# Q and k of a pair of heads projected between the scores of the pair ahead, sums turned by transposes, and a feed-forward layer in one block

## The chip, the core and the metric

One core of one Trainium2 chip runs the whole kernel in one launch. The metric is the time on the device in microseconds (us), the median of the runs. TensorE multiplies matrices into PSUM, which has 8 banks of 128 partitions by 512 float32; VectorE and ScalarE read PSUM, GpSimd only SBUF. SyncE starts the transfers. Each engine runs its own instructions in order and waits on semaphores for the others.

## What is computed

A decoder of twelve sublayers (four layers of self-attention, attention to a context, and a feed-forward part) for 4 batches of 512 tokens with 256 features; before each sublayer comes a layer norm, behind it the residual. The change touches five of them. Three go through the same function (L0_xattn, L1_attn, L3_attn: softmax attention with 16 heads of 16), the two others are, cut to what matters:

```python
def _L1_ffn_ref(x, W_fc, ln_w, ln_b, W_proj):
    h = jnp.einsum('btd,hd->bth', x, absmean(W_fc))        # ternary weights, 256 -> 1024
    h = jax.nn.gelu(h, approximate=False)
    h = layernorm(h, ln_w, ln_b)
    return jnp.einsum('bth,dh->btd', h, absmean(W_proj))   # 1024 -> 256

def _L2_xattn_ref(query, key, value, mask, Wq, bq, Wk, bk, Wv, bv, Wo, bo):
    q = (query @ Wq.T + bq).reshape(b, -1, H, DK)          # 16 heads of 64
    k, v = ...                                             # the same, from the context
    scores = jnp.einsum('bhqd,bhkd->bhqk', q, k) / jnp.sqrt(jnp.float32(DK))
    attn = jax.nn.softmax(jnp.where(mask == 0, -1e20, scores), axis=-1)
    return jnp.einsum('bhqk,bhkd->bhqd', attn, v) ... @ Wo.T + bo
```

## The kernel before, in words

Tokens lie in NT = 4 tiles of P = 128 partitions, or, turned, features on partitions and T = 512 tokens side by side. A loop over the 4 batches runs nine sublayers, then the routed experts for all batches, then a loop over the batches runs the last three. A sublayer is one or several *blocks*: in a block each engine has its own program, written out by hand, and the next block begins when all engines have ended this one. There is no planner: the order on each queue is the order of the Python loops. SyncE's queue of a sublayer's first block starts the fetch of the next sublayer's weights (`fetch`).

**softmax_heads** (L559, called at L1046, L1357, L2285; 12 calls in a run). Eight pairs of heads are computed in two forms, scores by rows for the maximum (`row_scores`, L668; VectorE's maximum L799) and by columns for the exp (`col_scores`, L696; ScalarE L891). The values have a column of ones, so p @ v (`weigh`, L715) leaves the sum of a head in the row behind its 16 rows. At the end, for each group of 4 heads: `totals` (L727) brings the sums onto the rows by 4 matmuls with the output as the stationary and 4 columns of a selection (`net.gather`) as the moving operand, VectorE inverts them (L836) and widens them to each partition of a head (L838), `spread_inverse` (L734) turns them by 4 matmuls with the identity, VectorE multiplies (L842), and `project` (L741) adds the group's output. These stand in TensorE's queue between the column scores of the last two pairs. The maxima of a pair are turned by `pe.transpose` (`put`, L683).

**L1_ffn** (L1418) has five blocks: copies of fc and proj into a rounded type, half on ScalarE and half on VectorE (L1434, L1439); up projection and gelu (`products`, L208, L160); statistics of each row (L1468, L1471), 1/std on GpSimd (L1462) and the normalised h (L1474); 32 transposes (L1483), scale and offset on ScalarE (L1490), the rounded high part on VectorE (L1497) and the low part shared by VectorE and GpSimd (L1500, L1506); and `add_output` (L960): output of one tile after another (L978), added to x (L990), with the norm for the next sublayer behind each tile (`behind_tile`, L300) and transposes of it (`turn_rest`, L335). `keep_warm` (L100) puts idle matmuls (L108) in TensorE's queue. `ternary` (L1382) makes the two weights ternary once, before the first batch; they are stored and fetched again in each batch.

**L2_xattn** (L1864) has three blocks. The first projects q and k of all 8 pairs (16 jobs, L1894) with a high part on ScalarE (L1909) and a low part on VectorE (L1920), and the values (8 jobs, L1901, L1926), over all 8 banks. The second (`heads_of_64`, L1703) runs 32 units, a unit being a pair of heads and a tile of queries: `scores` (L1731: 3 terms of high and low parts), maximum and mask on VectorE (L1784), two exps on ScalarE (L1838), `turn` two units later (8 transposes, L1742), copies on VectorE and ScalarE (L1792, L1846), `weigh` seven units later (p @ v, L1753). GpSimd puts 1/sum of a pair on a diagonal (L1825) and `spread` (L1762) multiplies it by ones; VectorE scales (L1806). Banks 0 to 3 hold scores, 4 and 5 transposes, 6 p @ v, 7 the spread. The third is `add_output`.

## Time and profile before

| what | value |
|---|---|
| runs | 3905.13 us median of 3, 3898.87 to 3908.4 |
| the profiled execution | 3904.32 us |
| its span (first to last instruction) | 3902.7 us |
| mean granted clock of TensorE | 0.918 of full |
| instructions | 48749 |

The span lies 1.6 us inside the execution's time. The profile names engines PE (TensorE's matmuls), PEld (its weight loads, which overlap), DVE (VectorE), ACT (ScalarE), POOL (GpSimd) and SP (SyncE). A row of a group has busy time, mean of one, then the idle time of its engine just before such instructions and what ended it. The granted clock is a share of 2.4 GHz, 0.5 being 1.2 GHz.

### The profile page before, as it was taken

The page shows a single profiled execution, that of the slowest core. Times are in us where ns is not written, and L with a number is a line of the kernel's source. Part 1 is how long each engine was busy: PE and PEld are TensorE (multiplying, and loading weights), DVE is VectorE, ACT ScalarE, POOL GpSimd, SP SyncE. Part 2 cuts the span into 40 slices and gives each one's busy share as a digit, 9 for nine tenths or more (in the row PEclk, how much of TensorE's full clock was granted, in tenths as well). Part 3 has the DMA queues.
Part 4 walks back from the last instruction along what each step waited for, and adds up shares of the span by engine and source line. Part 5 has one row for each costly group of instructions (what it writes and reads, how often), then busy time and mean ns, then how long its engine had stood idle before and what let it go on. Part 6 is the DMA issues. An engine that isn't in the chain of part 4 may idle for free. (4 is left out here: it accounts for less than half of the span.)

```text
span 3902.7 us, 48749 instructions
## 1 busy us (share of the span) xinstructions
PE 3237.0 (83%) x18369; PEld 2105.7 (54%) x18369; DVE 1934.9 (50%) x4653; ACT 1235.7 (32%) x2331; POOL 405.2 (10%) x405
## 2 busy tenths in 40 slices
PE   4898799779879878987978897897695889888888
PEld 2475555446554545656444565654693455555555
DVE  3664555466455556635546654563113434343343
ACT  1523235242224433321534242152232214232132
POOL 1010101110010101001110101101102010010100
PEclk9999899889989988999989898997897898998899
DMA  4000100200010010011011001102772110202011
GB/s 174 20 15 23 69 12 1 94 14 14 23 70 11 30 65 14 14 41 51 12 43 53 14 15 41 62 1 84 269 298 99 56 45 1 92 9 89 12 47 51
DMA packets 53209, 209.27 MB, mean 54 GB/s; under 512 B 4976, under 2 KB 37616, under 8 KB 41328
## 3 DMA queue, kind: packets, MB, share of 16 engines
q1 hardware_dynamic: 48128, 198.85, 13.5%
q0 software_dynamic: 1536, 4.20, 0.3%
q8 instruction: 158, 2.59, 0.3%
q10 hardware_dynamic: 3312, 3.02, 0.2%
q14 instruction: 75, 0.61, 0.0%
HBM read 186.89 MB, written 19.16 MB: 53 GB/s over the span
## 5 line engine op out<-in xcount | busy, mean ns | idle before, releaser
L799 DVE TENSOR_REDUCE nmax<-psum 128x1 f32<-128x512 f32 (+3 forms) x768 | 391.6, 551 | 162.0 <-PE psum L673 129.3
L324 POOL TENSOR_TENSOR rstd<-rstd,consts 128x1 f32<-128x1 f32 x160 | 94.4, 597 | 2017.9 <-DVE rstd L285 2017.9
L891 ACT ACTIVATE probs_odd<-psum 128x1024 f32<-128x1024 f32 x192 | 155.6, 810 | 260.7 <-PE psum L701 185.2
L108 PE MATMUL psum<-select 128*128 128x512 f32 x520 | 189.2, 479 | 51.1 <-PEq L120 51.1
L668 PE MATMUL psum<-ks,qs 64*128 64x512 f32 (+3 forms) x768 | 173.9, 447 | 62.6 <-DVE nmax L799 60.9
L1838 ACT ACTIVATE exps<-exps,nmax 128x512 f32<-128x512 f32 x256 | 183.3, 717 | 71.5 <-DVE nmax L1784 71.0
L346 ACT ACTIVATE xc<-psum 128x256 f32<-128x256 f32 x144 | 55.3, 384 | 459.0 <-PE psum L331 458.9
L1784 DVE CUSTOM_DVE_ANT_0 exps<-psum,mrows 128x512 f32<-128x512 f32 x256 | 166.1, 689 | 67.8 <-PE psum L1731 64.7
L891 ACT ACTIVATE probs_even<-psum 128x1024 f32<-128x1024 f32 x192 | 153.6, 811 | 107.6 <-PE psum L701 72.2
L668 PEld LDWEIGHTS psum<-ks,qs 64*128 64x128 f32 x768 | 75.1, 188 | 202.5 <-DVE nmax L799 122.2
L696 PE MATMUL psum<-qs,ks 64*128 64x512 f32 (+3 forms) x768 | 162.6, 415 | 6.8 <-ACT ks L857 5.9
L715 PE MATMUL psum<-probs_odd,v 128*32 128x512 f32 (+3 forms) x768 | 166.3, 512 | 0.0
L715 PE MATMUL psum<-probs_even,v 128*32 128x512 f32 (+3 forms) x768 | 166.3, 512 | 0.0
L108 PEld LDWEIGHTS psum<-select 128*128 128x128 f32 x520 | 104.2, 222 | 71.9 <-issue 56.9
L1742 PE MATMUL psum<-consts,exps 128*128 128x128 f32 x1024 | 138.9, 279 | 4.0 <-DVE arena L1792 1.5
L1742 PEld LDWEIGHTS psum<-consts,exps 128*128 128x128 f32 x1024 | 109.4, 141 | 56.1 <-ACT exps L1838 39.8
L741 PE MATMUL psum<-arena,o 128*128 128x256 f32 x384 | 130.5, 499 | 9.4 <-DVE o L842 9.4
L1753 PE MATMUL psum<-arena,v 128*64 128x512 f32 x512 | 134.8, 608 | 3.6 <-ACT arena L1851 3.2
L475 PE MATMUL psum<-k,q 128*128 128x512 f32 (+3 forms) x192 | 90.7, 635 | 53.7 <-PEq L120 53.7
L1144 PE MATMUL psum<-qkv_high,xc_parts 128*128 128x512 f32 x384 | 129.9, 414 | 0.0
L2364 PE MATMUL psum<-arena,hidden 128*128 128x256 f32 x512 | 119.6, 379 | 0.0
L2352 PE MATMUL psum<-xc,arena 128*128 128x512 f32 x256 | 114.6, 595 | 0.0
(405 smaller groups left out, 6776.9 us busy)
## 6 DMA issues: line engine op xcount, KB each, us to landing
arena<-in_w SPq DMA_DIRECT2D x23, 1028.0 KB, 5.0
arena<-in_w SPq DMA_DIRECT2D x23, 1024.0 KB, 5.4
arena<-in_pack_L_ffn SPq DMA_DIRECT2D x4, 5184.5 KB, 15.0
arena<-in_pack_L_xattn SPq DMA_DIRECT2D x4, 4744.0 KB, 15.2
arena<-in_pack_L_ffn SPq DMA_DIRECT2D x4, 4120.0 KB, 12.7
arena<-in_pack_L_attn SPq DMA_DIRECT2D x5, 2432.0 KB, 8.8
arena<-in_pack_L_attn SPq DMA_DIRECT2D x9, 1280.0 KB, 5.5
arena<-ternary SPq DMA_DIRECT2D x4, 2056.0 KB, 7.8
```

The lines of the kernel that those rows point to most:

```text
L108: pe.matmul(self.psum[:, bank, :], self.select[:, 0, :], self.select[:, 0:BANK // P, :], start=True, stop=True)
L668: mm = pe.matmul(net.psum[:, bank_of(s + j), 0:w], qs[half, p, qt * P:(qt + 1) * P], ks[half, p, 0:w], start=True, stop=not causal)
L696: mm = pe.matmul(net.psum[:, 3 + 2 * (n % 2) + j, lo:T], ks[half, p, kt * P:(kt + 1) * P], qs[half, p, lo:T], start=True, stop=not causal)
L715: mm = pe.matmul(net.psum[u * PITCH:(u + 1) * PITCH, 7, lo:T], v[:, kt, 4 * g + u, :], probs((2 * g + u // 2) * steps + kt)[:, u % 2, lo:T ...
L741: mm = pe.matmul(net.psum[:, 1 + t // 2, t % 2 * D:(t % 2 + 1) * D], o[:, g, t * P:(t + 1) * P], W["wo"][:, g * D:(g + 1) * D], start=g == ...
L799: dve.tensor_reduce(nmax[:, p, qt, n % 2:n % 2 + 1], net.psum[:, bank_of(s), 0:w], AX.X, ALU.max, negate=True).then_inc(row_read, 1)
L891: act.activation(probs(n)[:, :, lo:T], net.psum[:, first:first + 2, lo:T], ACT.Exp, scale=scale).then_inc(probs_done, 1)
L1144: mm = pe.matmul(net.psum[:, 2 * slot(n) + h, :], parts[src][:, c, t * P:(t + 1) * P], w[:, j, at:at + BANK], start=c == 0 and i == 0, sto ...
L1742: mm = pe.transpose(net.psum[:, 4 + j, kt * P:(kt + 1) * P], e[:, m % ring, kt * P:(kt + 1) * P], net.ident)
L1753: mm = pe.matmul(net.psum[half, 6, :], v[:, kt, 2 * p + j, :], turned[p % 2][:, kt, j, :], start=kt == 0, stop=kt == NT - 1, tile_position ...
L1784: dve.tensor_tensor_reduce(e[:, m % ring, :], net.psum[:, 2 * (u % 2) + j, :], mrows[:, u % NT, :], -DK ** -0.5, 1e20, ALU.add, ALU.min, n ...
L1838: act.activation(e[:, m % ring, :], e[:, m % ring, :], ACT.Exp, bias=nmax[:, m % ring:m % ring + 1], scale=-1.0, accum_out=total[:, p % 2, ...
```

## The change

- softmax_heads: the 4 matmuls of `totals` and the 4 of `spread_inverse` become `pe.transpose`; VectorE reads the sums at column HD of each head's 32 columns.
- `ternary`: ln_b, laid on 128 columns, is multiplied by proj (8 matmuls) and the product kept as a new weight "bo" of L1_ffn, which `add_bias` adds to x.
- L1_ffn becomes one block. GpSimd copies a quarter of the weights (proj's first half). Only the mean is taken off h; 1/std is multiplied in at the last add, ln_w in the copies out of PSUM. The first four chunks of tiles 0 and 1 are turned between up projections, those of 2 and 3 behind them. The output is summed chunk by chunk for all four tiles, in banks 4 and 5.
- L2_xattn becomes one block. Only q and k of pair 0 come first; those of pair p + 1 are projected in units 0 and 1 of pair p through bank 7, the values in units 0 to 5 through banks 6 and 7. 1/sum is widened by a GpSimd copy and turned by 4 transposes. The second copy of a transposed tile stands behind the unit's second exp, VectorE's scaling ahead of its copy, the spread ahead of the unit's transposes. The output is summed pair by pair.
- The mask is fetched while L2_attn runs, one sublayer earlier.

The diff, cut to its core:

```diff
                     for t in range(NT):
-                        mm = pe.matmul(net.psum[:, 0, 4 * t:4 * t + 4], o[:, g, t * P:(t + 1) * P], net.gather[:, 0:PITCH:8],
-                                       start=True, stop=True)
+                        mm = pe.transpose(net.psum[:, 0, t * P:(t + 1) * P], o[:, g, t * P:(t + 1) * P], net.ident)
                     mm.then_inc(totals_done, 1)
...
                     for t in range(NT):
-                        mm = pe.matmul(net.psum[:, 0, t * P:(t + 1) * P], wide_inverse[:, t, :, :].rearrange("p h d -> p (h d)"),
-                                       net.ident, start=True, stop=True)
+                        mm = pe.transpose(net.psum[:, 0, t * P:(t + 1) * P], wide_inverse[:, t, :, :].rearrange("p h d -> p (h d)"), net.ident)
                     mm.then_inc(spread_done, 1)
...
-                    dve.reciprocal(inverse[:, g % 2, :, :], net.psum[:, 0, 0:NT * 4].rearrange("p (t h) -> p t h", t=NT)).then_inc(inverse_done, 1)
+                    dve.reciprocal(inverse[:, g % 2, :, :], net.psum[:, 0, :].rearrange("p (t h d) -> p t h d", t=NT, d=PITCH)[:, :, :, HD]).then_inc(inverse_done, 1)
...
+                pe.wait_ge(step, 9)
+                pe.wait_ge(shift_done, 1)
+                for c in range(F // P):
+                    mm = pe.matmul(net.psum[:, 1, 0:D], shift[:, c, :], W["proj"][:, c * D:(c + 1) * D], start=c == 0, stop=c == F // P - 1)
+                mm.then_inc(bias_done, 1)
...
+                dve.tensor_copy(shift[:, :, :], W["ln_b"].unsqueeze(2).broadcast_to([P, F // P, P])).then_inc(shift_done, 1)
+                dve.wait_ge(bias_done, 1)
+                dve.tensor_copy(W["bo"], net.psum[:, 1, 0:D])
...
+            @block.gpsimd
+            def _(pool):
+                pool.tensor_copy(proj[:, 0:F], W["proj"][:, 0:F]).then_inc(proj_done, 1)
+                add_bias(start, pool, bias_done)
+                for t in range(NT):
+                    pool.wait_ge(guarded, t + 1)
+                    pool.tensor_tensor(rstd[:, t:t + 1], rstd[:, t:t + 1], net.minus_half[:, 0:1], ALU.pow).then_inc(rstd_done, 1)
+                roots(norm, pool)
+
...
+                def turn(t, c):
+                    return pe.transpose(turned(c)[:, t * P:(t + 1) * P], h[:, t, c * P:(c + 1) * P], net.ident)
+
+                def turn_early(t):
+                    pe.wait_ge(centred, t + 1)
+                    for c in range(early):
+                        mm = turn(t, c)
+                        if t == NT - 1:
+                            mm.then_inc(turned_done, 1)
+
+                def project(c):
+                    pe.wait_ge(low_done, max(c + 1, 2))
+                    if c == 0:
+                        pe.wait_ge(proj_done, 2)
+                    for t in range(NT):
+                        for part in (high, low):
+                            mm = pe.matmul(output(t), part[:, c, t * P:(t + 1) * P], proj[:, c * D:(c + 1) * D],
+                                           start=c == 0 and t % 2 == 0 and part is high,
+                                           stop=c == chunks - 1 and t % 2 == 1 and part is low, skip_group_check=True)
+                        if c == chunks - 1:
+                            mm.then_inc(out_done, 1)
+
+                for n in range(2 * NT):
+                    up(n)
+                    if n in (5, 7):
+                        turn_early(n // 2 - 2)
+                turn_early(NT - 2)
+                turn_early(NT - 1)
+                for c in range(early, chunks):
+                    for t in range(NT):
+                        mm = turn(t, c)
+                    mm.then_inc(turned_done, 1)
+                for c in range(chunks):
+                    project(c)
+                turn_rest(norm, pe, 0)
...
+                act.activation(fc[:, 0:F], W["fc"][:, 0:F], ACT.Copy).then_inc(fc_first, 1)
+                for n in range(2 * NT):
+                    t, half = divmod(n, 2)
+                    act.wait_ge(up_done, n + 1)
+                    act.activation(h[:, t, half * BANK:(half + 1) * BANK], net.psum[:, n % 4, :], ACT.Gelu).then_inc(gelu_done, 1)
+                for c in range(chunks):
+                    act.wait_ge(turned_done, c + 1)
+                    act.activation(high[:, c, :], turned(c), ACT.Copy, scale=W["ln_w"][:, c:c + 1]).then_inc(high_done, 1)
+                copy_turned(norm, act)
 
...
+                dve.tensor_copy(fc[:, F:], W["fc"][:, F:]).then_inc(fc_second, 1)
+                dve.tensor_copy(proj[:, F:], W["proj"][:, F:]).then_inc(proj_done, 1)
                 for t in range(NT):
                     for half in range(2):
+                        dve.wait_ge(gelu_done, 2 * t + half + 1)
...
+                    dve.wait_ge(mv_done, t + 1)
+                    dve.tensor_scalar(h[:, t, :], h[:, t, :], mv[:, t, 0:1], None, ALU.subtract).then_inc(centred, 1)
+                    dve.tensor_scalar(rstd[:, t:t + 1], mv[:, t, 1:2], LN_EPS, None, ALU.add).then_inc(guarded, 1)
...
+                    dve.scalar_tensor_tensor(out=low[:, c, :], in0=turned(c), scalar=W["ln_w"][:, c:c + 1], in1=high[:, c, :].bitcast(F32),
+                                             op0=ALU.mult, op1=ALU.subtract).then_inc(low_done, 1)
...
+                    dve.scalar_tensor_tensor(out=x[:, t, :], in0=output(t), scalar=rstd[:, t:t + 1], in1=x[:, t, :],
+                                             op0=ALU.mult, op1=ALU.add).then_inc(added, 1)
+                    behind_tile(norm, dve, t, added)
...
+    value_jobs = {0: [(0, 0, 6)], 1: [(1, 0, 6)], 2: [(2, 0, 6), (3, 0, 7)], 3: [(0, 1, 6), (1, 1, 7)], 4: [(2, 1, 6)], 5: [(3, 1, 6)]}
...
+    def projects(u):
+        p = u // NT + 1
+        return (p, u % NT) if u % NT < 2 and p < pairs else None
...
+                def job(p, is_k):
+                    if p:
+                        pe.wait_ge(low_done, 2 * p + is_k)
+                    if p == 1 or p == 2:
+                        pe.wait_ge(value_read, values_before(NT * (p - 1) + is_k))
+                    if p >= 4:
+                        pe.wait_ge(o_done, p - 3)
+                    w, src = (W["wk"], cc) if is_k else (W["wq"], xc)
+                    for c in range(NC):
+                        mm = pe.matmul(net.psum[:, 6 if is_k and p == 0 else 7, :], w[:, c * F + p * P:c * F + (p + 1) * P], src[:, c, :],
+                                       start=c == 0, stop=c == NC - 1)
+                    mm.then_inc(job_done, 1)
...
                 def spread(p):
-                    pe.wait_ge(diagonal_done, p + 1)
+                    pe.wait_ge(widened, p + 1)
+                    pe.wait_ge(low_done, min(2 * (p + 4), 2 * pairs))
                     if p:
                         pe.wait_ge(o_done, p)
-                    for j, half in enumerate(halves):
-                        mm = pe.matmul(net.psum[half, 7, :], net.ones_pp[:, 0:DK], diagonal[:, j, :, :].rearrange("p t n -> p (t n)"),
-                                       start=True, stop=True, tile_position=(0, half.start))
+                    for t in range(NT):
+                        mm = pe.transpose(net.psum[:, 7, t * P:(t + 1) * P], wide[:, t, :, :].rearrange("p j d -> p (j d)"), net.ident)
                     mm.then_inc(spread_done, 1)
...
+                def project(c):
+                    pe.wait_ge(o_done, c + 1)
+                    if c == 0:
+                        pe.wait_ge(max_done, 2 * units)
+                    for t in range(NT):
+                        mm = pe.matmul(output(t), oc[:, c, t * P:(t + 1) * P], W["wo"][:, c * D:(c + 1) * D],
+                                       start=c == 0 and t % 2 == 0, stop=c == pairs - 1 and t % 2 == 1, skip_group_check=True)
+                        if c == pairs - 1:
+                            mm.then_inc(out_done, 1)
+
+                for is_k in range(2):
+                    job(0, is_k)
                 for u in range(units + late):
                     if u < units:
                         scores(u)
+                        if projects(u):
+                            job(*projects(u))
+                        for i, (t, h, bank) in enumerate(value_jobs.get(u, ())):
+                            values(t, h, bank, values_before(u))
+                    if u >= late and (u - late) % NT == NT - 1:
+                        spread((u - late) // NT)
                     if 0 <= u - lag < units:
                         turn(u - lag)
                     if u >= late:
-                        if (u - late) % NT == NT - 1:
-                            spread((u - late) // NT)
                         weigh(u - late)
+                for c in range(pairs):
+                    project(c)
+                turn_rest(norm, pe, 0)
...
+                dve.wait_ge(mask_loaded, 16)
+                dve.tensor_scalar(mrows[:, :, :], raw_mask, 0, MASKED, ALU.is_equal, ALU.mult).then_inc(mask_done, 1)
+                for is_k in range(2):
+                    low(0, is_k)
                 for u in range(units + late):
                     if u < units:
                         maxima(u)
+                        if projects(u):
+                            low(*projects(u))
+                        for i, (t, h, bank) in enumerate(value_jobs.get(u, ())):
+                            values(values_before(u) + i, t, h, bank)
+                    if u > late and (u - late) % NT == 0:
+                        scale((u - late) // NT - 1)
                     if 0 <= u - lag < units:
                         copy_first(u - lag)
                         if (u - lag) % NT == NT - 1:
                             invert((u - lag) // NT)
-                    if u > late and (u - late) % NT == 0:
-                        scale((u - late) // NT - 1)
                 scale(pairs - 1)
+                dve.wait_ge(bias_done, 1)
+                for t in range(NT):
+                    dve.wait_ge(out_done, t // 2 * 2 + 2)
+                    dve.tensor_tensor(x[:, t, :], x[:, t, :], output(t), ALU.add).then_inc(added, 1)
+                    behind_tile(norm, dve, t, added)
...
-                    pool.tensor_tensor(diagonal[:, :, :, :].rearrange("p j t n -> p (j t) n"),
-                                       net.ident.unsqueeze(1).broadcast_to([P, 2 * NT, P]),
-                                       inverse[:, p % 2, :, :].rearrange("p j t -> p (j t)").unsqueeze(2).broadcast_to([P, 2 * NT, P]),
-                                       ALU.mult).then_inc(diagonal_done, 1)
+                    pool.tensor_copy(wide[:, :, :, :].rearrange("p t j d -> p (t j) d"),
+                                     inverse[:, p % 2, :, :].rearrange("p t j -> p (t j)").unsqueeze(2).broadcast_to([P, 2 * NT, DK]))\
+                        .then_inc(widened, 1)
+                roots(norm, pool)
...
                     if u < units:
                         exp(u, 0)
+                        if projects(u):
+                            high(*projects(u))
+                        exp(u, 1)
                     if 0 <= u - lag < units:
                         copy_second(u - lag)
-                    if u < units:
-                        exp(u, 1)
                     if u >= late and (u - late) % NT == NT - 1:
                         copy_out((u - late) // NT)
...
-                    if name == "L2_xattn":
+                    if name == "L2_attn":
...
```

## Rows read from the trace of the kernel before

**Rows 1.** The page's part 1, busy time of each engine over the whole span.
```profile
PE 3237.0 (83%) x18369; PEld 2105.7 (54%) x18369; DVE 1934.9 (50%) x4653; ACT 1235.7 (32%) x2331; POOL 405.2 (10%) x405
```

**Rows 2.** Busy time by stretch, batch 0: length, engines in order, granted clock, DMA share, GB/s.
```profile
407.60:456.00 48.40, 27.72 (x145) 24.35 (x145) 24.05 (x50) 15.38 (x23) 8.99 (x10) 0.79 0.11 39
522.80:565.30 42.50, 41.44 (x96) 18.17 (x97) 18.60 (x25) 11.02 (x17) 2.35 (x1) 1.00 0.08 25
565.30:670.30 105.00, 100.72 (x608) 52.53 (x609) 68.83 (x184) 68.97 (x169) 15.17 (x8) 1.00 0.00 1
670.30:688.40 18.10, 17.18 (x80) 14.20 (x80) 5.37 (x20) 1.54 (x4) 2.36 (x4) 1.00 0.00 0
```

**Rows 3.** The softmax heads' sums, by line: busy, mean ns, idle before.
```profile
L734 PE MATMUL psum<-consts,wide_inverse 128*128 128x128 f32 x384 | 66.5, 326 | 14.0 <-DVE wide_inverse L838 14.0
...
L683 PE MATMUL psum<-consts,spread 128*128 128x128 f32 x384 | 62.0, 284 | 0.9
...
L727 PE MATMUL psum<-consts,o 128*128 128x4 f32 x384 | 56.5, 270 | 17.9 <-ACT o L867 9.0 <-DVE qs L815 4.7 <-DVE o L842 4.1
```

**Rows 4.** Timeline of TensorE, the last group of L0_xattn in batch 0.
```profile
177.97 2.08 PE L734 MATMUL psum<-consts,wide_inverse 128*128 128x128 f32 x8 [0.81 <-DVE wide_inverse L838]
180.83 3.64 PE L741 MATMUL psum<-arena,o 128*128 128x256 f32 x8 [0.78 <-DVE o L842]
```

**Rows 5.** Busy time by stretch, inside L1_ffn of batch 0.
```profile
423.12:429.67 6.55, 0.00 (x0) 0.02 (x1) 4.78 (x11) 0.00 (x0) 1.27 (x2) 0.50 0.00 0
429.95:433.36 3.41, 3.41 (x18) 3.41 (x17) 1.32 (x2) 2.33 (x3) 1.24 (x1) 0.50 0.02 5
433.40:435.30 1.90, 1.75 (x16) 1.51 (x14) 1.83 (x5) 1.90 (x3) 0.48 (x1) 1.00 0.00 0
```

**Rows 6.** Timeline of TensorE, L1_ffn of batch 0.
```profile
409.91 8.90 PE L208 MATMUL psum<-fc,xc_parts 128*128 128x512 f32 x32 [3.45 <-PEq L120]
429.68 5.48 PE L1483 MATMUL psum<-consts,h 128*128 128x128 f32 x32 [10.87 <-PEq L120]
```

**Rows 7.** Timeline of VectorE, L1_ffn of batch 0.
```profile
419.75 4.85 DVE L1468 BATCH_NORM_STATS2 stats<-h 128x6 f32<-128x512 f32 x8 [10.82 <-PEq L120]
...
426.39 2.98 DVE L1474 TENSOR_SCALAR h<-h,mean_var,rstd 128x1024 f32<-128x1024 f32 x4 [1.48 <-POOL rstd L1462]
```

**Rows 8.** Timeline of TensorE, L1_ffn's down projection, first, 25th and 37th matmul.
```profile
441.72 0.55 PE L978 MATMUL psum<-proj,hc_high 128*128 128x256 f32 x1 [6.57 <-PEq L120]
...
446.98 0.30 PE L978 MATMUL psum<-proj,hc_high 128*128 128x256 f32 x1
...
448.43 0.28 PE L978 MATMUL psum<-proj,hc_high 128*128 128x256 f32 x1
```

**Rows 9.** Groups by line: high and low parts in L2_xattn's first block.
```profile
L1920 DVE SCALAR_TENSOR_TENSOR q_low<-psum,arena,q_high 128x512 fp32r<-128x512 f32 x32 | 24.0, 750 | 39.6 <-ACT q_high L1909 39.6
...
L1909 ACT ACTIVATE q_high<-psum,arena 128x512 fp32r<-128x512 f32 x32 | 22.0, 687 | 38.0 <-PE psum L1894 38.0
```

**Rows 10.** Timeline of all engines, the tail of L1_attn in batch 0.
```profile
363.45 0.42 DVE L847 TENSOR_TENSOR x<-x,psum 128x256 f32<-128x256 f32 x1 [2.17 <-PE psum L741]
...
370.33 1.10 PE L208 MATMUL psum<-xc,arena 128*128 128x512 f32 x2 [0.73 <-PEq L120]
```

**Rows 11.** Timeline of TensorE, one pair of heads of L2_xattn's second block.
```profile
612.34 0.50 PE L1731 MATMUL psum<-k_high,q_high 64*128 64x512 f32 x2
...
614.25 1.08 PE L1762 MATMUL psum<-arena,consts 128*64 128x512 f32 x4
...
622.16 0.50 PE L1731 MATMUL psum<-k_high,q_high 64*128 64x512 f32 x2
...
625.08 0.50 PE L1731 MATMUL psum<-k_high,q_high 64*128 64x512 f32 x2
```

**Rows 12.** Timeline of all engines, the tail of L2_xattn in batch 0.
```profile
684.39 0.42 DVE L990 TENSOR_TENSOR x<-x,psum 128x256 f32<-128x256 f32 x1 [2.20 <-PE psum L978]
...
688.44 0.43 DVE L1964 CUSTOM_DVE_ANT_0 sq<-xn 128x256 f32<-128x256 f32 x1 [1.42 <-PEq L120]
```

239 lines of the change are left out of this document (104 added, 135 removed), and 1 row of the table WIDTHS.

## The prediction

> **What bounds the kernel now.** First the shares: TensorE is busy for 3237 of the span's 3902.7 us, VectorE for 1935, ScalarE for 1236 [rows 1]. An average over twelve sublayers doesn't say which engine a change must shorten, so next I read the stretches that the diff touches [rows 2], in batch 0; the other three batches repeat them. L1_ffn takes 48.40 us with TensorE busy for 27.72 of them at a granted clock of 0.79: there no engine is the bound, the order of the work is. L2_xattn takes 42.50 + 105.00 + 18.10 = 165.6 us with TensorE busy for 41.44 + 100.72 + 17.18 = 159.3 at full clock: TensorE is the bound, and only TensorE's work or its gaps can give time. In the softmax heads (12 calls, 4 groups each) the sums of a group (L727) and their spread (L734) cost 56.5 and 66.5 us of TensorE, and the idle time before them is only 17.9 and 14.0 us over 48 groups each [rows 3]: the tail of a call is a full TensorE queue, broken by short chains over VectorE.
>
> **Part A, softmax heads: sums and spread by transposes.** A group of 4 float32 matmuls leaves 8 matmul records, two for each [rows 4]; the 4 transposes of L683 (x384 for 96 groups) leave one each [rows 3]. By group: L727 56.5/48 = 1.18 us, L734 66.5/48 = 1.39, four transposes 62.0/96 = 0.65. So 1.18 + 1.39 - 2 x 0.65 = 1.27 us less for each of 48 groups, 61 us. L683 ran at full clock; the last spread of each call runs at 1.2 GHz (2.08 us for one group [rows 4]), and there four transposes would cost about 0.4 more than 0.65 (16 to 18 transposes filled 3.41 us at that clock [rows 5]): 12 x 0.4 = 5 back, 56. VectorE reads 16 columns with a stride instead of side by side, at no cost: the count is the same. What is late next is the exp that the p @ v of the same tile needs: I take 8 us off for it. **Gain 48**, bounds 25 (only the sums' part, (1.18 - 0.65) x 48) and 57.
>
> Here a mechanism speaks against the change: fewer busy cycles, and the clock may fall earlier. The row first: in L1_ffn TensorE did nothing from 423.12 to 429.67 at clock 0.50, then nothing but transposes from 429.95 to 433.36, still at 0.50, and from 433.40 the clock was 1.00 [rows 5]. Transposes lifted it. The Trainium skill ("TensorE: Matmul & The Clock Gate", Part 4: PE-mode transpose) says that the full clock does not engage for them, as they aren't counted as busy in the same way. By that rule the sum would lose what the second rival costs; the trace contradicts the rule, so I go by the row.
>
> **Part B, L1_ffn in one block**, counted from its start at 407.6, and compared with the next sublayer's start at 456.0 [rows 2].
> - Up projection: starts 1.0 us earlier, since it waits for fc's two half copies and not for all four and a block's end, 408.9 for 409.91 [rows 6]. VectorE's copy now runs beside GpSimd's copy of proj; a cast can be stretched (bound: +0.8 us, once). TensorE's 32 matmuls took 8.90 us [rows 6]; end about 418.5 with two tiles' first transposes in between.
> - Statistics and centring: before, 4.85 us of statistics began only at 419.75 and the normalised h was ready at 426.39 + 2.98 = 429.4 [rows 7]. Now each tile has 4.85/4 + 2.98/4 + about 0.5 of small steps and waits = 2.5 to 2.7 us, starting behind the first gelu at about 411.3 but for the first tile waiting until 413.1 for its second half: 413.1 + 0.7 + 1.3 for the rest of tile 0, then 3 x 2.6 = 422.8. The power for 1/std leaves the path: rstd is applied in the last add.
> - Transposes: 20 are left behind tile 3; at 1.2 GHz 0.21 each, at full clock 0.11: end at 425.2 to 427.0; I take 426.5. TensorE is nearly idle from 418.5 to 422.8, as it was from 418.8 [rows 6], so the low clock that followed there stays.
> - High and low part: before, one value on ScalarE, a cast on VectorE and a subtraction shared with GpSimd filled the time from the transposes at 429.68 to the projection at 441.72 [rows 6, 8]. Now one ScalarE copy with a scale (0.69, as L1909) and one VectorE step (0.75, as L1920) [rows 9] for each of 8 chunks, in step with each other: last one about 430. The work is hidden beside the down projection.
> - Down projection: 64 matmuls, chunk by chunk, each chunk 8. The pitch was 5.26/24 = 0.22 us at low and 1.45/12 = 0.12 at full clock [rows 8]. Behind 20 transposes I take full clock: 64 x 0.12 = 7.7, end 434.4; at low clock for half of it 3 more.
> - End: the outputs of all tiles come in the last chunk, so the adds and norms no longer hide. The same form of end, in L1_attn, took 370.33 - 363.45 = 6.9 us from first add to next sublayer [rows 10]: first add 433.9, next sublayer 440.8, plus 0.7 for semaphores that the sum forgets: 441.5.
> That is 14.5 us less for each of 4 batches, **gain 58**. Bounds for a batch: 11 (a stretched cast 0.8, low clock for half of the projection 3) and 16.5 (no drop of the clock at all).
> The bias is now the projected ln_b, added on GpSimd (2.35 us, the one GpSimd instruction of the second stretch in [rows 2]) beside the up projection; VectorE waits for it only ahead of the last adds, so it costs nothing.
>
> **Part C, L2_xattn in one block.** TensorE's work is kept: 96 matmul records of projections (41.44 us [rows 2], 0.43 each), 32 units of scores, transposes and p @ v at 625.08 - 622.16 = 2.92 us [rows 11], and the output projection. A pair took 625.08 - 612.34 = 12.74, of which 4 x 2.92 = 11.68 are units; the other 1.06 is the spread at 614.25, less a wait of some 0.15. Four transposes in its place: 0.55, so 0.5 for a pair with the wait, 4.0 for a batch.
> Gaps: the first units of the second block are without p @ v and ran behind VectorE and ScalarE; 105.00 less 8 x 12.74 = 101.9 is 3.1 us, now filled with projections; two block ends, 1.0 and about 1.6. Costs: the first scores wait for k's high and low part, 0.69 + 0.75 + 0.2 = 1.7 [rows 9]; the end is 6.9 us behind the first add instead of 688.44 - 684.39 = 4.1 behind the last [rows 12] with the first add 0.85 before the last matmul's end: 2.0 more. Around 14 jobs and 8 spreads the switches between kinds of matmul cost about 0.1 each: 2.0.
> 4.0 + 3.1 + 2.6 - 1.7 - 2.0 - 2.0 = 4.0; I take 3.5, as the order of ScalarE (second copy behind the second exp) and of VectorE (scale ahead of the first copy) can each hold a transpose by 0.1. **Gain 14** over four batches. Bounds: -18 (a quarter of a us lost in each of 128 units) and +26 (no switches, no held transposes).
> Is a job's chain covered? q or k of a pair goes through bank 7, ScalarE 0.69, VectorE 0.75; behind the job TensorE has transposes and p @ v (2.0) and the next scores (0.9), longer than the 1.7 of the chain. VectorE had 68.83/8 = 8.6 us of work a pair, ScalarE 68.97/8 = 8.6 [rows 2]; with the parts of q and k they come to 10.1 and 10.0, of a pair's 15.6 on TensorE. The mask's fetch moves one sublayer up on SP's queue, ahead of nothing that waits; its conversion on VectorE, now the first thing in the block, hides under the first two jobs.
>
> **Part D, once.** Eight matmuls on float32 weights behind ternary's last step, in series with everything: 4 of this width took 3.64 us at low clock [rows 4], so 7.3, and some in full clock: 6, plus two copies and their waits: **cost 7.5**, bounds 5 and 10.
>
> **The sum.** 48 + 58 + 14 - 7.5 = 112.5 us, against the profiled execution's own 3904.32 (span 3902.7, 1.6 around it): 3791.8. The median of the runs shown, 3905.13, is 0.8 above it: 3792. A measurement of this kernel tells about 0.3%, 12 us, from no change.
>
> **Rivals.**
> 1. L2_xattn gives nothing or loses: the in-order queue stops at bank 7 or at a copy for 0.5 us in each of 32 units, in place of a gain of 14. For it: VectorE and ScalarE get 2 us more per job unit. Against: the cover above. For four batches 4 x 16 = 64. Time 3792 + 14 + 64 = 3870. Chance 0.12.
> 2. Transposes don't hold the clock. A group's projection at low clock took 3.64 us [rows 4]; half of it, 1.8, would be added to each of three middle groups, 5.4, with their p @ v about 6 us a call, 72; in L1_ffn 64 x 0.10 for the projection and 20 x 0.10, 8.4 a batch, 34. Time 3898. Against: [rows 5]. Chance 0.06. This is the rule of the skill's page above.
> 3. Slower: the low clock in L2_xattn. Its place is the joined block, where TensorE had 1.00 throughout [rows 2]. If the waits of jobs leave it idle often enough for the clock to fall over a third of the block's 139 us, that third takes twice its time, 46 us a batch, 185 in all: 3977. It decides from 28 us a batch, a fifth of the block. For it: jobs wait for a bank that two engines must clear. Against: the same units ran there at full clock. Chance 0.03.
> 4. More gain: the tails give their full 57 and L1_ffn 16.5 a batch, L2_xattn 7: 3765. Chance 0.15.
> 5. The change doesn't do what it says, the transposes leave two records each: part A 0, time 3840. Against: L683. Chance 0.02.
> My forecast has the rest, 0.62: 3765 to 3820 on its own. The range for 8 in 10 is 3748 to 3848, which leaves out rivals 1 (its worse half), 2 and 3. Faster by over 0.3% is all but rivals 2 and 3: 0.91; within 0.3% is rival 2: 0.06; slower is rival 3: 0.03.
>
> **What would show it.** Right: L727 and L734 with 192 records each instead of 384, near 0.65 us a group; L1_ffn 33.9 us long; L2_xattn about 162 us long with TensorE busy above 95%; 7.5 us more before the first layernorm. Wrong: a granted clock of 0.5 in more of the tails or in L2_xattn, idle time of TensorE before the scores or the transposes of L2_xattn, or a down projection of L1_ffn at a pitch of 0.22.

## The result, and the profile after

The changed kernel takes 3759.1 us (median of 4 runs, 3757.9 to 3762.3), the kernel before 3904.6 in the same comparison: ratio 0.963, 95% interval 0.9613 to 0.9647. That is 146 us less, where 113 were forecast: 33 us below the forecast of 3792, inside its range, and nearest to the fourth rival (3765). The profiled execution took 3759.34 us, span 3757.4. Times of kernels below are medians; lengths of stretches, busy times and clock times are those of each kernel's one profiled execution, which can lie up to 9 us from its median.

Part 1 of the page, against [rows 1]: TensorE has 96 us less of work, GpSimd 38 and VectorE 7 less, ScalarE what it had.

```profile
PE 3141.2 (84%) x18001; PEld 2015.7 (54%) x18001; DVE 1927.6 (51%) x4655; ACT 1236.3 (33%) x2327; POOL 367.4 (10%) x405
```

Busy time by stretch, batch 0, against [rows 2] (columns as there): L1_ffn, L2_attn, L2_xattn up to its output projection, and the rest of L2_xattn.

```profile
403.00:433.62 30.62, 23.67 (x144) 19.60 (x145) 21.90 (x50) 13.41 (x22) 8.75 (x10) 0.95 0.16 61
433.62:503.09 69.47, 60.33 (x488) 43.11 (x489) 38.08 (x88) 11.82 (x19) 10.28 (x12) 0.92 0.22 86
503.09:647.03 143.94, 140.28 (x705) 70.97 (x705) 87.19 (x208) 81.19 (x184) 8.13 (x9) 1.00 0.00 1
647.03:667.20 20.17, 17.43 (x82) 14.15 (x80) 5.78 (x22) 2.14 (x5) 2.36 (x4) 1.00 0.00 0
```

L1_ffn went from 48.40 to 30.62 us, and its granted clock from 0.79 to 0.95. L2_xattn went from 165.6 to 164.1. L2_attn, unedited but for the mask's fetch that now runs beside it, is 2.7 us longer, at 0.92.

The softmax heads by line, against [rows 3]: first of the kernel before the one line that matters now and was not shown, the output projection of these calls, then the four lines of after.

```profile
L741 PE MATMUL psum<-arena,o 128*128 128x256 f32 x384 | 130.5, 499 | 9.4 <-DVE o L842 9.4
```

```profile
L739 PE MATMUL psum<-arena,o 128*128 128x256 f32 x384 | 104.9, 421 | 9.4 <-DVE o L840 9.4
...
L683 PE MATMUL psum<-consts,spread 128*128 128x128 f32 x384 | 62.1, 284 | 0.9
...
L733 PE MATMUL psum<-consts,wide_inverse 128*128 128x128 f32 x192 | 31.8, 288 | 14.3 <-DVE wide_inverse L836 14.3
...
L727 PE MATMUL psum<-consts,o 128*128 128x128 f32 x192 | 31.2, 286 | 19.4 <-ACT o L865 9.0 <-DVE o L840 5.7 <-DVE qs L813 4.8
```

The edited steps went from 56.5 + 66.5 to 31.2 + 31.8 us, 60.0 less, with 192 records each. The projection's 384 matmuls, untouched, went from 130.5 to 104.9, 25.6 less: the same work, at a mean of 421 ns for 499. The last group of L0_xattn in batch 0 shows how, against [rows 4]: its projection took 3.64 us there (the records 0.43 us apart, as at the low clock) and 1.99 here (0.22 apart, as at the full clock).

```profile
181.04 0.65 PE L727 MATMUL psum<-consts,o 128*128 128x128 f32 x4 [0.72 <-ACT o L865]
182.51 0.66 PE L733 MATMUL psum<-consts,wide_inverse 128*128 128x128 f32 x4 [0.81 <-DVE wide_inverse L836]
183.95 1.99 PE L739 MATMUL psum<-arena,o 128*128 128x256 f32 x8 [0.78 <-DVE o L840]
```

Adding up stretches of both traces over all calls gives the balance: softmax calls 1255.1 to 1170.7 us (-84.4), L1_ffn 193.6 to 121.5 (-72.1), L2_xattn 662.5 to 656.5 (-6.0), the stretch before the first layernorm 49.2 to 56.9 (+7.7), L2_attn 267.3 to 275.1 (+7.8), everything else +2. By the trace's clock records TensorE stood at 1.2 GHz for 643 us of the span before and for 514 after.

### The profile page after: what moved, and what is told of

It is laid out like the page before. It is cut to its first block and busy times, and to the rows that moved or that the text cites. A ratio compares the mean times of both kernels' runs of the same rounds, so it can differ in the third digit from the quotient of the medians.

```text
span 3757.4 us, 47855 instructions
## 1 busy us (share of the span) xinstructions
PE 3141.2 (84%) x18001; PEld 2015.7 (54%) x18001; DVE 1927.6 (51%) x4655; ACT 1236.3 (33%) x2327; POOL 367.4 (10%) x405
## 5 line engine op out<-in xcount | busy, mean ns | idle before, releaser
L2438 PE MATMUL psum<-xc,arena 128*128 128x512 f32 x256 | 114.6, 595 | 0.0
L739 PE MATMUL psum<-arena,o 128*128 128x256 f32 x384 | 104.9, 421 | 9.4 <-DVE o L840 9.4
L750 PE MATMUL psum<-xc,arena 128*128 128x512 f32 x224 | 99.6, 596 | 11.4 <-PEq L120 11.4
## 6 DMA issues: line engine op xcount, KB each, us to landing
arena<-in_pack_L_ffn SPq DMA_DIRECT2D x4, 5184.5 KB, 15.2
```

The costliest lines, as they stand in the source:

```text
L2438: mm = pe.matmul(net.psum[:, n % depth, :], W["down"][:, at:at + P], xc[:, c, :], start=c == 0, stop=c == NC - 1)
```

## Experiments: the parts one by one

Two questions were open: whether the parts add up, and why the softmax calls gave 84 us where their upper bound was 57.

**Part A alone** (the edits of L727, L734 and the strided reciprocal; nothing else).

> Part A alone: both sums' steps of the softmax heads by transposes, L1_ffn, L2_xattn and ternary as before. In the profile of the whole change the twelve softmax calls are 84 us shorter, where I had forecast 48 with 57 as the upper bound. Theory 1 (the clock): the surplus is time at the full clock that the tails won because TensorE's work in them is cut shorter by shorter steps, so it belongs to this part alone: 3904 - 84 = 3820, and the time at the low clock falls by about 60 to 100 us against before. Theory 2 (place): part A alone gives what the step count gives, 48 to 55, and the rest comes from the calls being shifted against the clock by the other parts: 3849 to 3857.

Measured: 3819.5 us, ratio 0.9785 (0.9763 to 0.9808), 85.5 less. The surplus belongs to part A; theory 2 (place) is out. Theory 1 said more than that, namely why; the run with each transpose issued twice, below, tests it. The time at 1.2 GHz in the twelve calls fell from 191 to 98 us.

**Parts B and D alone, and part C alone.**

> Part B and part D alone (L1_ffn in one block, its bias projected once in ternary), the rest as before. From the stages of the whole change: L1_ffn 72 less, L2_attn 8 more (its start at the low clock), ternary 7.7 more, sum 56 less: 3848. If the centring and the transposes at full clock depend on the other parts, the forecast's own 58 - 7.5 = 50 comes out: 3854.

Measured: 3853.8, ratio 0.9868 (0.9849 to 0.9886), 51 less. L1_ffn alone gave 193.6 - 123.5 = 70.1 in the profiled run; 7.8 of it went to the first stretch, 7.1 to L0_xattn (one call of 109.4 us among three of 102), 4.6 to L3_xattn and 2.7 to L2_attn. Nothing was edited in the last three. So the second expectation (3854) came out in its number, but not for its reason: L1_ffn gave 70 and not 58.

> Part C alone (L2_xattn in one block). From the stage of the whole change: 6 less, 3898. By my forecast for this part: 14 less, 3890. By the first rival: 64 more, 3968. TensorE busy 157 to 158 of 164 us, and the tail from the first add to the next sublayer 6.9 us.

Measured: 3893.3, ratio 0.9971 (0.9954 to 0.9988), 11.6 less with an uncertainty of some 7. That doesn't tell its two first expectations (3898 and 3890) apart. L2_xattn was 656.4 us, 6.1 less; the rest is outside it: the unedited L0_xattn is 8 us shorter here, where it was 7 longer in the run with parts B and D. Shifts of that size come and go in stretches that nobody touched. The first rival (3968) is out. The three parts sum to 85.5 + 51.2 + 11.6 = 148, the whole to 146: within the uncertainty they add up.

**Each transpose issued twice.** The diff against part A alone, at both steps:

```diff
-                        mm = pe.transpose(net.psum[:, 0, t * P:(t + 1) * P], ...)
+                        for _ in range(2):
+                            mm = pe.transpose(net.psum[:, 0, t * P:(t + 1) * P], ...)
```

> Part A with every transpose of the two steps issued twice, the second over the first, so that TensorE is busy about as long in them (8 records a group, 1.3 us) as with the float32 matmuls of before (1.18 and 1.39). If the surplus comes from the chains being short (TensorE spends less, so the whole tail is tighter), it is lost here: 3896 to 3904, and the low clock lies where it lay before. If it comes from what is issued (transposes hold the clock, float32 matmuls on few columns don't), the low clock stays away as in the run with each transpose once, and the time is that run's plus 48 x 1.3 = 62 us.

Measured: 3872.0, ratio 0.991 (0.9893 to 0.9927): 33 less than before, though TensorE has as many records in these steps as before. It is 53 more than part A alone, where the expectation reckoned 62. Timeline of TensorE in this kernel, last group of L1_attn in batch 0:

```profile
352.41 1.09 PE L728 MATMUL psum<-consts,o 128*128 128x128 f32 x8 [0.81 <-ACT o L867]
354.32 1.09 PE L735 MATMUL psum<-consts,wide_inverse 128*128 128x128 f32 x8 [0.81 <-DVE wide_inverse L838]
356.19 1.99 PE L741 MATMUL psum<-arena,o 128*128 128x256 f32 x8 [0.78 <-DVE o L842]
```

The same group of the kernel before, with the same three waits of 0.8 us:

```profile
356.62 1.06 PE L727 MATMUL psum<-consts,o 128*128 128x4 f32 x8 [0.81 <-ACT o L867]
358.49 2.08 PE L734 MATMUL psum<-consts,wide_inverse 128*128 128x128 f32 x8 [0.81 <-DVE wide_inverse L838]
361.34 3.78 PE L741 MATMUL psum<-arena,o 128*128 128x256 f32 x8 [0.78 <-DVE o L842]
```

Neither a shorter tail nor less work explains the surplus, then: the waits are the same and the time of the sums nearly so, and still the projection takes 1.99 instead of 3.78. What differs is what TensorE was given. How much it was given counts too: the changed kernel, with each transpose once, has the low clock in this very group, after the same waits.

```profile
356.75 3.78 PE L739 MATMUL psum<-arena,o 128*128 128x256 f32 x8 [0.78 <-DVE o L840]
```

Of the 12 last groups of the calls, all 12 projections took over 3 us before, 5 in part A alone, 6 in the changed kernel and none here. The Trainium skill ("TensorE: Matmul & The Clock Gate", Part 4: PE-mode transpose) says that transposes don't engage the full clock; by that rule this kernel would gain nothing from the clock and take the 3896 to 3904 us of the first expectation. The trace disagrees: the projection's mean here is 386 ns, lower than in the kernel before (499), and no group's projection in it took over 3 us.

**One half at a time.** Only L727 by transposes, and only L734.

> Only the sums of a group (L727) by transposes, their spread (L734) as before. Busy time of TensorE says 56.5 - 31.7 = 25 us less: 3880. The whole of part A gave 85 us, 26 more than the two busy times together (25 and 35), and with its transposes issued twice it still gave 33. Theory N: the low clock came from the narrow matmuls of the sums (4 columns each), so this half has the surplus: 25 + 26 = 51 less, 3854, and the low clock in the twelve calls falls from 191 us to near the 98 of part A. Theory B: the surplus belongs to both halves or to the tail's length: 3868 or more.

> Only the spread (L734) by transposes, the sums (L727) as narrow matmuls as before. Busy time says 66.5 - 31.8 = 35 us less: 3870. Theory N (the narrow matmuls of the sums bring the low clock): nothing beyond that, 3870, and the low clock in the twelve calls stays near 191 us. Theory B (both halves, or the tail's length): 3857 or less.

Measured: sums alone 3854.0 (ratio 0.9869, 0.9842 to 0.9896), spread alone 3891.4 (0.9955, 0.9937 to 0.9973). The sums' half, which saves the less work (25 us), brings 51; the other, of which 35 were expected, saves 29 in its own line (66.5 to 37.1, in part still at the low clock) and brings 14. In the profiled execution its twelve calls are 33 shorter (1255.1 to 1221.8) and other stretches 13 longer; how much of that is due to the edit is not shown. Theory N (the narrow matmuls of the sums bring the low clock) was met to the microsecond for the sums, and missed for the spread (3870) by 21; theory B (3868 or more for the sums, 3857 or less for the spread) missed both.

**Matmuls as before, but wide.** The decisive one for theory N: no transposes at all, only the 4-column form gone (VectorE's reciprocal reads with the stride of the changed kernel).

```diff
-                        mm = pe.matmul(net.psum[:, 0, 4 * t:4 * t + 4], o[:, g, t * P:(t + 1) * P], net.gather[:, 0:PITCH:8],
+                        mm = pe.matmul(net.psum[:, 0, t * P:(t + 1) * P], o[:, g, t * P:(t + 1) * P], net.ident,
                                        start=True, stop=True)
```

> The kernel before, with one edit: the sums of a group (L727) stay float32 matmuls, two records each, but against the whole identity, 128 columns instead of 4, and VectorE reads every 32nd column. At full clock a group then costs 1.16 us, as L734, for 1.03 to 1.06: 48 x 0.12 = 6 us more work on TensorE. Theory N (the narrow matmuls bring the low clock): the low clock in the twelve calls falls from 191 us to about 80, as with transposes, and the time is 3905 - 26 + 6 = 3885. Theory T (it must be transposes): 3905 to 3915, the low clock as before.

Measured: 3876.0, ratio 0.9927 (0.9909 to 0.9944), 29 less though no matmul fewer is issued, and 9 below theory N's 3885. Theory T (it must be transposes) is out. The `sum` lines of the busy-time view over the twelve calls (length, then busy time of each engine) and the projection's line, for the kernel before, then this one:

```profile
sum 1255.10, PE 1105.55 PEld 644.82 DVE 668.70 ACT 521.00 POOL 82.08; mean PE 92.13 PEld 53.73 DVE 55.72 ACT 43.42 POOL 6.84
```

```profile
sum 1217.90, PE 1063.18 PEld 610.67 DVE 668.48 ACT 520.61 POOL 82.11; mean PE 88.60 PEld 50.89 DVE 55.71 ACT 43.38 POOL 6.84
```

```profile
L741 PE MATMUL psum<-arena,o 128*128 128x256 f32 x384 | 102.8, 415 | 9.4 <-DVE o L842 9.4
...
L734 PE MATMUL psum<-consts,wide_inverse 128*128 128x128 f32 x384 | 56.6, 292 | 14.2 <-DVE wide_inverse L838 14.2
...
L727 PE MATMUL psum<-consts,o 128*128 128x128 f32 x384 | 54.9, 286 | 19.4 <-ACT o L867 9.0 <-DVE o L842 5.7 <-DVE qs L815 4.7
```

L734, whose code is that of before, went from 66.5 to 56.6 us, and the projection from 130.5 to 102.8. All kernels side by side. Length and TensorE's busy time are the `sum` lines of each, the mean is that of the projection's line. A group's projection is 8 records; it takes 1.9 to 2.0 us at full clock and 3.6 or more at the low one, and "slow groups" counts those over 3 us. The last two columns add up the clock records inside the calls and in the whole span:

```
kernel        median  profiled  12 calls  TensorE busy  a projection matmul  slow groups of 48  at 1.2 GHz: calls, span
before        3905    3904      1255.1    1105.6        499 ns               20                 191, 643    4-column sums
spread alone  3891    3884      1221.8    1073.7        506 ns               21                 164, 634    4-column sums
wide sums     3876    3867      1217.9    1063.2        415 ns                6                  85, 559
A, twice      3872    3875      1207.5    1046.4        386 ns                0                  65, 555
sums alone    3854    3848      1189.2    1035.0        409 ns                5                  79, 554
A alone       3819    3821      1174.3    1019.5        420 ns                7                  98, 575
```

The two kernels with the 4-column sums have 164 and 191 us at 1.2 GHz in the calls, the four without them 65 to 98, whether transposes or matmuls took their place. (The runs with only B or only C, also with those sums, have 205 and 178, and 21 and 17 slow groups.) In the whole span it is 626 to 643 us with the 4-column sums and 554 to 575 without, so the low clock didn't just move out of the calls. Theory N stands. Widths between 4 and 128 columns were not tried.

## Experiments: the ends of the joined blocks

**L1_ffn's end.** Eight matmuls on constants, `net.keep_warm(pe, 8, bank=3)`, between its last projection and `turn_rest`.

> The whole change, and eight more matmuls on constants in L1_ffn between the last projection and the first transposes of the norm, where TensorE is idle from 426.5 to 428.8. In the whole change the clock fell from 430.8 to 437.6, and L2_attn became 2.7 us longer in three of four batches than in the kernel before. If that idle time is the cause, L2_attn is back at 66.8 and the time is 3751; if not, 3759.

Measured: 3748.1, ratio 0.9598 (0.9569 to 0.9626). Timeline of TensorE in the changed kernel, from the last projection on, and then in this one:

```profile
425.89 0.63 PE L108 MATMUL psum<-select 128*128 128x512 f32 x2
428.84 0.44 PE L331 MATMUL psum<-consts,xn 128*128 128x128 f32 x2 [2.32 <-DVE xn L291]
```

```profile
425.06 2.46 PE L108 MATMUL psum<-select 128*128 128x512 f32 x10
428.01 0.44 PE L331 MATMUL psum<-consts,xn 128*128 128x128 f32 x2 [0.50 <-DVE xn L291]
```

The wait of 2.32 us is down to 0.50. L1_ffn and L2_attn of batch 0 have these rows in this kernel:

```profile
402.00:431.70 29.70, 24.66 (x152) 20.57 (x152) 21.90 (x50) 13.42 (x22) 8.73 (x10) 1.00 0.17 63
```

```profile
431.90:498.70 66.80, 57.57 (x488) 41.57 (x488) 37.97 (x88) 11.68 (x19) 10.28 (x12) 0.97 0.23 90
```

L2_attn is back at 66.8 us in all four batches, with the mask's fetch still in it, so its 7.8 us were the idle wait at the end of L1_ffn, as the expectation said. The wait's price is not fixed: with parts B and D alone the same wait cost L2_attn 2.7 us in all. In the profiled execution L3_attn is 8 us shorter too, and other stretches longer; that was not forecast. The times' ranges don't overlap (3744.2 to 3757.5 here, 3757.9 to 3762.3 for the change), but the intervals of the ratios do, a little; about 11 us are likely, not certain.

**The softmax tails filled too.** Three such matmuls ahead of the sums, the spread and the projection of the last group, and eight ahead of the norm's first transposes.

> The whole change, and matmuls on constants (written to a free bank, read by nobody) where TensorE waits in the last group of each softmax call: three ahead of the sums, of the spread and of the projection, eight ahead of the first transposes of the norm. In the whole change TensorE waits 0.8 us three times there (352.97 to 356.75 in L1_attn), the clock falls at 355.7 and the last projection takes 3.78 us instead of 1.9. If idle time in the tail is what brings the fall, the low clock goes from L1_attn's tail (4 x 1.9 us at least) and from the calls of L3_attn, and the time is 3745 to 3750. If the fall comes whatever TensorE does there, the time is 3759 or, with the extra matmuls in the way, up to 3765.

Measured: 3767.0, ratio 0.9641 (0.9613 to 0.9669): no gain, where 3745 to 3750 was expected if idle time brings the fall. L1_attn of batch 0 stays at full clock, but L1_ffn behind it no longer does:

```profile
276.20:366.30 90.10, 82.85 (x706) 49.81 (x706) 48.99 (x124) 39.32 (x64) 4.29 (x7) 1.00 0.04 16
```

```profile
403.60:435.40 31.80, 25.25 (x144) 20.71 (x144) 21.88 (x50) 13.36 (x22) 8.70 (x10) 0.90 0.16 59
```

Three of four L1_attn calls are 1.0 to 1.1 us shorter; all four L1_ffn are 1.2 to 2.5 us longer (121.5 to 127.7 in sum). Time at 1.2 GHz went from 92 to 61 us in the softmax calls and from 9 to 26 in L1_ffn. What brings it back there was not tried by itself. Part of the missing gain is in the calls themselves: the twelve are only 2.3 us shorter in sum (1170.7 to 1168.4), with 36 us more of TensorE's time for the added matmuls.

**L2_xattn's output tile by tile**, in four banks:

```diff
-                for c in range(pairs):
-                    project(c)
+                for t in range(NT):
+                    project(t)
```

> The whole change, with L2_xattn's output projection tile by tile (outputs in four banks) instead of chunk by chunk. In the whole change the end from the last matmul's end, 661.1, to the next sublayer at 667.2 takes 6.1 us; tile by tile in the kernel before it took 4.1 from the last add. If the end of the block is what part C paid for its join, 2 us a batch come back: 3751. If the last pair's scaling now holds the first tile, nothing: 3759.

Measured: 3763.0, ratio 0.963 (0.9613 to 0.9647), no gain, though the step itself does what was expected. The `sum` lines over the four L2_xattn and then over the four last softmax calls (L3_attn), of the changed kernel:

```profile
sum 656.50, PE 630.79 PEld 340.52 DVE 371.90 ACT 333.35 POOL 41.98; mean PE 157.70 PEld 85.13 DVE 92.97 ACT 83.34 POOL 10.50
...
sum 416.90, PE 363.03 PEld 210.15 DVE 219.56 ACT 162.50 POOL 38.80; mean PE 90.76 PEld 52.54 DVE 54.89 ACT 40.63 POOL 9.70
```

and of this one:

```profile
sum 648.70, PE 629.91 PEld 341.25 DVE 372.97 ACT 333.17 POOL 41.89; mean PE 157.48 PEld 85.31 DVE 93.24 ACT 83.29 POOL 10.47
...
sum 422.20, PE 372.15 PEld 214.93 DVE 219.80 ACT 162.37 POOL 38.70; mean PE 93.04 PEld 53.73 DVE 54.95 ACT 40.59 POOL 9.68
```

L2_xattn is 7.8 us shorter, 2.0 a batch; L3_attn is 5.3 longer with 9 us more of TensorE's time for the same instructions, L2_attn 2.6 and the small steps between batches 4.3. The low clock fell elsewhere than in the changed kernel: 68 us of it in L3_attn instead of 44, and 548 in the span instead of 514.

**All together.** `best` has the tile-by-tile output, L1_ffn's last two chunks tiles 0 and 1 first, and L1_ffn's eight extra matmuls; `best_warm` has the softmax tails filled as well.

> The whole change with three edits: L2_xattn's output tile by tile, the last two chunks of L1_ffn's down projection tiles 0 and 1 first, and eight matmuls on constants ahead of the first transposes of L1_ffn's norm. 3759 - 8 (L2_xattn's end) - 11 (L2_attn at full clock, as measured) - 3 (0.7 us for each L1_ffn) = 3737. Where the clock's falls come back elsewhere: 3748.

> The same with the matmuls on constants in the last group of the softmax calls too. Alone these moved the low clock from the calls' tails (91 to 61 us) into the start of L1_ffn (9 to 26 us) and gained nothing. If it comes back there again: within 5 us of the run without them. If L1_ffn keeps its clock this time, 10 less.

Measured: 3751.4 (ratio 0.9597, 0.958 to 0.9614) and 3740.1 (0.9583, 0.9562 to 0.9604; 3735 to 3751). The second is the fastest kernel here: its interval lies below that of the change (0.9613 to 0.9647), some 19 us by the medians. Its span has 442 us at 1.2 GHz instead of 514, and its twelve calls are at

```profile
sum 1163.00, PE 1046.86 PEld 583.53 DVE 668.18 ACT 520.45 POOL 82.14; mean PE 87.24 PEld 48.63 DVE 55.68 ACT 43.37 POOL 6.85
```

against 1170.7 for the change. `best` came out near the worse of its two expectations (3748): L1_ffn 4.5 and L2_xattn 7.9 shorter than in the change, as reckoned, and 5.8 given back in L0_xattn and 5.9 in the norms ahead of L3_attn. `best_warm` gained the 10 us of its second expectation, but not where that put them: L1_ffn did go to the low clock (14 us, 122.0 long in sum), and the gain over `best` is in L3_attn (418.4 to 406.9), L0_xattn (5.5) and the norms. The two profiled executions overstate it: that of `best` is the slowest of its four (3758.4), that of `best_warm` the fastest (3735.4).

## Why the prediction was right or wrong, point by point

**Part A: sign and step right, size wrong** (48, bounds 25 to 57; measured 85.5 alone, 84.4 within the whole). The cost of a group was right: 0.65 and 0.66 us, 192 records, 60.0 saved where 61 was counted. What failed is the step that has the last spread of each call run at 1.2 GHz and takes 12 x 0.4 = 5 back for it, and nothing for the projections behind. The low clock was taken as fixed to the place; it hung on what TensorE did ahead of it. With the 4-column sums gone about half of it went (191 to 92 us in the calls), and the projections, which the forecast left out as untouched, gave 25.6 us: 20 of their 48 groups were slow before, 7 after. The 8 us taken off for exps came out as about 5: length less TensorE's busy time in the calls went from 1255.1 - 1105.6 = 149.6 to 1170.7 - 1016.5 = 154.2; that the exps are what TensorE waits for there is not shown. So it was 60 + 26 - 5, and 3 in other lines, against 61 - 5 - 8. (The upper bound of 57 is one more than the 56 of the forecast's own working.)

**Part B: the step was mis-sized by 3.5 us a batch** (14.5 forecast in L1_ffn, 48.40 to 33.9; measured 17.8, to 30.6). TensorE's timeline in the changed kernel:

```profile
404.14 5.77 PE L1475 MATMUL psum<-fc,xc_parts 128*128 128x512 f32 x24 [2.27 <-ACT fc L1516]
...
410.10 2.10 PE L1475 MATMUL psum<-fc,xc_parts 128*128 128x512 f32 x8
...
415.57 2.40 PE L1479 MATMUL psum<-consts,h 128*128 128x128 f32 x20 [1.63 <-DVE h L1537]
418.12 0.39 PE L1494 MATMUL psum<-proj,hidden_high 128*128 128x256 f32 x1 [0.15 <-DVE hidden_low L1541]
```

and VectorE's:

```profile
407.90 0.76 DVE L1537 TENSOR_SCALAR h<-h,mean_var 128x1024 f32<-128x1024 f32 x1
...
412.47 0.75 DVE L1537 TENSOR_SCALAR h<-h,mean_var 128x1024 f32<-128x1024 f32 x1
...
414.76 0.75 DVE L1537 TENSOR_SCALAR h<-h,mean_var 128x1024 f32<-128x1024 f32 x1
...
425.72 0.48 DVE L1547 SCALAR_TENSOR_TENSOR x<-psum,rstd,x 128x256 f32<-128x256 f32 x1 [3.70 <-PE psum L1494]
```

Counted from the block's start, the last tile was centred at 12.5 us (415.5 - 403.0) where 15.2 was forecast: the first tile was 1.8 earlier (408.66 - 403.0 = 5.7 for 415.1 - 407.6 = 7.5), as the up projection stayed at full clock, took 7.87 us instead of 8.90 and let the second gelu start 0.9 us behind the first instead of 1.4; and a tile took 2.29 (414.76 - 412.47) instead of 2.6. The 20 transposes took 2.40 us, since the step failed by which TensorE is nearly idle there and the low clock stays: it waited only 0.65 and 1.63 us there and kept 1.00. The projection ran at a pitch of 0.12, 418.12 to 426.05, as forecast; from first add to next sublayer it was 433.62 - 425.72 = 7.9 (7.6 forecast). The gain in its own stretch lies above the bound of 16.5 a batch, but the join paid 2.0 a batch back in L2_attn, on average, by the idle wait at its end. The forecast ended its count at the next sublayer's start and so missed what that wait does behind it. Net of both, (72.1 - 7.8)/4 = 16.1, within the bounds.

**Part C: right sign, 2 us a batch short** (3.5 forecast, 1.5 measured; 14 and 6 over four batches). The projection of the output began 143.94 us after the block's start instead of 147.50: 3.6 less, where the forecast's steps up to it, as taken, came to 3.5 + 2.0 = 5.5. The end cost 2.07 more (18.10 to 20.17), 2.0 forecast, and the run with tiles gave exactly that back. By line in L2_xattn of batch 0, first before (q and k, then v; the spread last), then after:

```profile
L1894 PE MATMUL psum<-xc,arena 128*128 128x512 f32 x32 | 15.1, 594 | 0.7 <-PEq L120 0.7
L1894 PE MATMUL psum<-cc,arena 128*128 128x512 f32 x32 | 15.0, 592 | 0.0
...
L1901 PE MATMUL psum<-arena,cc 128*128 128x512 f32 x32 | 13.9, 592 | 0.0
...
L1762 PE MATMUL psum<-arena,consts 128*64 128x512 f32 x32 | 8.6, 611 | 0.0
```

```profile
L1803 PE MATMUL psum<-xc,arena 128*128 128x512 f32 x32 | 15.8, 617 | 0.7 <-PEq L120 0.7
L1803 PE MATMUL psum<-cc,arena 128*128 128x512 f32 x32 | 15.7, 614 | 0.0
L1813 PE MATMUL psum<-arena,cc 128*128 128x512 f32 x32 | 14.9, 598 | 0.0
...
L1859 PE MATMUL psum<-consts,wide_inverse 128*128 128x128 f32 x32 | 5.2, 286 | 0.0
```

The projections, now between other kinds of matmul, took 46.4 - 44.0 = 2.4 more (2.0 forecast), the spread gave 3.4 (4.0 with its wait). The step that failed is that of the gaps, 3.1 + 2.6 - 1.7 = 4.0: length less busy time up to the projection went from 147.5 - 142.16 = 5.3 to 143.94 - 140.28 = 3.7, so 1.7 instead of 4.0. Left are the first scores' wait for k's low part, 1.56 us, and the emptying at the end of the units:

```profile
508.33 0.50 PE L1825 MATMUL psum<-k_high,q_high 64*128 64x512 f32 x2 [1.56 <-DVE k_low L1897]
```

```profile
636.22 1.06 PE L1836 MATMUL psum<-consts,exps 128*128 128x128 f32 x8 [0.57 <-DVE arena L1922]
642.71 1.51 PE L1849 MATMUL psum<-arena,v 128*64 128x512 f32 x6 [0.79 <-ACT arena L2001]
```

TensorE was busy for 157.70 of 164.10 us, 96%, and at 1.00 throughout: the cover of a job's chain held, and neither rival 1 nor rival 3 happened.

**Part D: right** (7.5; measured 7.7, 49.2 to 56.9). The matmuls took 6.34 us, mostly at the low clock, as the forecast assumed.

```profile
43.14 6.34 PE L1399 MATMUL psum<-arena,shift 128*128 128x256 f32 x16 [8.99 <-DVE shift L1421]
```

```profile
43.10:46.50 3.40, 3.36 (x8) 2.76 (x9) 0.00 (x0) 0.00 (x0) 0.00 (x0) 1.00 0.00 0
```

Eight records fill 3.36 us: they start 0.43 us apart, as the projection's 8 records do where they take 3.78 us, and only the last ones 0.22. The 1.00 in this row is no measurement: the trace's first clock record begins at 48.5 us, and a view gives 1.00 where there is none.

**Rivals.** The second, transposes that don't hold the clock (3898), is refuted by the result and by the run with each one issued twice. The fourth, more gain (3765), names the right direction, but its time is near by luck. Its terms, 57 + 4 x 16.5 + 4 x 7 - 7.5 = 143.5, give 3762; of these the 57 for the tails was 27 too little and the 7 a batch for L2_xattn 5.5 too much, 22 in all, and the two nearly cancel.

## What to carry to other kernels

Price a step not only by its own time but by what it does to TensorE's granted clock behind it: here the projection that nobody had edited gave 26 us beside the 60 of part A's own lines. A very narrow matmul that looks cheap (1.06 us a group against 1.16 for the wide one) can be the dear one; try the wide form or a transpose, and read the mean of an untouched line behind it. And judge a local gain by the whole time: L2_xattn's end gave its 7.8 us and the kernel did not get faster, as other stretches then ran at the low clock (548 us of the span instead of 514).

## What the runs showed of the hardware that was not expected

- Float32 sums on 4 columns, followed by short waits, went with 1.2 GHz for 164 to 205 us of the twelve calls, in the four kernels that have them; the same sums on 128 columns, by matmuls or by transposes, for 65 to 98. The waits of a call's last group were the same 0.8 us.
- Transposes kept 2.4 GHz where there were enough of them: with eight records a group, all 12 projections behind the last ones ran at full clock (1.99 us where it had been 3.78); with four, 5 or 6 of the 12 still ran at the low clock.
- Matmuls on constants in an idle wait went with a shift of the low clock to a later stretch: in the softmax tails there were 30 us less of it, in L1_ffn 17 more, at no gain. In L1_ffn's end they freed L2_attn of 7.8 us.
